# Routing in three parts, last scores in two bank pairs, statistics in pieces, expert 0 behind the ranking

### Which function is being tuned?

```python
x = x + attn(layernorm(x))          # 16 heads of 8; scores (1 + arccos(clip(cos)))**-3.2
x = x + xattn(ctx, layernorm(x))    # 8 heads of 64, 256 rotary context keys and 256 latent keys, softmax
x = x + ffn(layernorm(x))           # top-1 of 8 experts

def route(tokens, router_w):        # 2048 tokens, capacity = ceil(2048 / 8 * 1.25) = 320
    probs = softmax(tokens @ router_w.T)
    top1_idx, top1_prob = argmax(probs), max(probs)
    order = lexsort((-top1_prob, top1_idx))
    # position of a token in its expert's group, by falling probability
    keep = pos_in_group < capacity
    return where(keep, top1_idx, 0)   # a dropped token goes to expert 0
# y = relu(tokens @ W1[e] + b1[e]) @ W2[e] + b2[e], hidden size 512, all in float32
```

### Which lines change?

The steps from 1 to 5 stay a loop; the ones before and behind it are written out call by call in the order in which each engine had them. For the last batch, queries and latent keys are copied by ACT, the maxima are turned in two lots, and the scores alternate between `psS` and `psC`. From there on the ring has two banks. Statistics of the inputs become calls of their own, in pieces of four tiles, the denominator of the angle kernel is folded into the scale (`LOG_SCALE`), and many waits that another wait covers are left out. The routing runs over tiles 0 to 11, 12 to 13 and 14 to 15 in turn: each part is compared with itself, and the earlier tiles with the tokens of the new part. All four blocks of expert 0 stand behind the last matmul of the ranking.

```diff
+PARTS = ((0, 12), (12, 14), (14, 16))
...
 # ACT
+            def last_scores_exp(u):
+                act.wait_ge(scores_done, 8 * LAST + u + 1)
+                banks = psC if u % 2 else psS
+                act.activation(E[:, u, :, :, :].rearrange("p h c q -> p h (c q)"), banks[:, :, :], ACT.Exp,
+                               scale=XD ** -0.5).then_inc(exps_done, 1)
...
+            def top_row(part, k, name):
...
+                act.activation(prow[:, a * P:z * P], w[:, 0:(z - a) * P], ACT.Copy).then_inc(work_read[bank], 1)
...
 # DVE
+            router_logits(7)
+            logit_shift(0)
+            top_probability(0)
+            top_expert(0)
+            order_tile(0, 0, 12)
...
+            order_tile(11, 11, 12)
+            logit_shift(1)
+            top_probability(1)
+            top_expert(1)
+            order_later(12, range(0, 8), 12)
+            order_later(13, range(8, 12), 12)
+            order_tile(14, 12, 14)
+            order_tile(15, 13, 14)
+            logit_shift(2)
+            top_probability(2)
+            top_expert(2)
+            order_later(16, range(0, 8), 14)
+            order_later(17, range(8, 14), 14)
+            order_tile(18, 14, 16)
+            order_tile(19, 15, 16)
+            destinations()
+
             dve.wait_ge(y0_stored, 4)
...
+            def order_tile(i, j, end):
...
+                dve.scalar_tensor_tensor(eqd[:, i % 2, :], own, pj, tri, ALU.is_equal, ALU.mult)
+                if j > 0:
+                    dve.tensor_scalar(row[:, 0:j * P], prow[:, 0:j * P], pj, None, ALU.is_lt)
+                if j < end - 1:
+                    dve.tensor_scalar(row[:, (j + 1) * P:end * P], prow[:, (j + 1) * P:end * P], pj, None, ALU.is_le)
+                dve.drain()
+                dve.scalar_tensor_tensor(row[:, j * P:(j + 1) * P], own, pj, eqd[:, i % 2, :], ALU.is_lt, ALU.add)\
+                   .then_inc(g_ready, 1)
+
+            def order_later(i, tiles, first):
...
+                for k, j in enumerate(tiles):
+                    last = dve.tensor_scalar(G[:, i % 4, 2 * k * P:2 * (k + 1) * P], prow[:, first * P:(first + 2) * P],
+                                             pm[:, j:j + 1], None, ALU.is_le)
+                last.then_inc(g_ready, 1)
...
 # PE
+            def last_scores(u):
+                if u == 0:
+                    pe.wait_ge(v_stored, 2 * NB)
+                if u in (2, 4, 6, 7):
+                    pe.wait_ge(exps_done, 8 * LAST + u - 1)
...
+            rank_later(17, range(8, 14), 14)
+            rank_tile(18, 14, 16)
+            rank_tile(19, 15, 16)
+            hidden(0, 0)
+            hidden(0, 1)
+            hidden(0, 2)
+            hidden(0, 3)
+            outputs(0)
...
+            hidden(3, 3)
+            outputs(3)
...
-            for j in range(NT):
-                m, part = j // 8, j % 8 // 2
-                if j % 2 == 0 and part < 2:
-                    hidden(m, (2 * part, 2 * part + 1))
-                elif j % 2 == 0:
-                    outputs(m, (2 * part - 4, 2 * part - 3))
-                pe.wait_ge(g_ready, j + 1)
...
+            pe.wait_ge(work_read[0], RING_TOTALS[0])
             inputs(4)
```

More of the change, by code:

```diff
@@ L92 @@
 )
-def ring_uses():
[L97 to L106, removed]
+FILLS_AFTER = (
[14 rows of a table added]
+)
+def ring_uses():
+    uses, totals = {}, [0] * RING
+    steps = [(name, t + shift) for t in range(1, 6) for name, shift in FILLS_STEP if 0 <= t + shift < NB]
+    at, banks = 0, RING
+    for use in FILLS_BEFORE + tuple(steps) + FILLS_AFTER:
+        bank = at % banks
+        uses[use] = (bank, totals[bank])
+        totals[bank] += 1
+        at += 1
+        if use == ("mT", LAST):
+            at, banks = 0, 2
+    return uses, totals
+USES, RING_TOTALS = ring_uses()
 def wait(engine, sem, value):
@@ L360, in step @@
                 differences(t, 2)
-            for t in range(FIRST, LAST):
+            for t in range(1, 6):
                 step(t)
+            differences(6, 0)
+            differences(6, 1)
+            differences(6, 3)
+            differences(6, 2)
+            differences(7, 0)
+            differences(7, 1)
+            differences(7, 3)
+            differences(7, 2)
             pool.wait_ge(dest_ready, 1)
@@ new lines, in logit_exp @@
+            def logit_exp(part):
+                act.wait_ge(lg_sub[part], 1)
+                a, z = PARTS[part]
+                act.activation(probs[:, a:z, :], tmp8[:, a:z, :], ACT.Exp).then_inc(lg_exp[part], 1)
+            def top_row(part, k, name):
+                a = PARTS[part][0] + 4 * k
+                z = min(a + 4, PARTS[part][1])
+                bank, u, w = W(name, LAST)
+                act.wait_ge(work_filled[bank], u + 1)
+                act.activation(prow[:, a * P:z * P], w[:, 0:(z - a) * P], ACT.Copy).then_inc(work_read[bank], 1)
@@ L524, in step @@
                 inverse_sums(t - 2, 1)
-            for t in range(FIRST, LAST):
+            for t in range(1, 6):
                 step(t)
[L529 to L541, removed]
+            angle_tables(5)
@@ L561, in load_statistics, with load_variances @@
                     dve.bn_stats(st[:, t, :], xs[:, t, :] if t < NT else cx[:, t - NT, :])
-            def load_variances(first, last):
+            def load_variances(first, last, ready):
                 dve.drain()
@@ new lines, in selectors, with emptied, late_maxima_zeroed, late_maxima @@
+            def selectors():
+                dve.wait_ge(xattn_w_loaded, 240)
+                dve.tensor_copy(sel_s[:, :, :].rearrange("p a k -> p (a k)"), sel_f).then_inc(dve_consts, 1)
+            def emptied(name, n):
+                bank, u, _ = W(name, n)
+                dve.wait_ge(work_read[bank], u + 1)
+            def late_maxima_zeroed():
+                dve.memset(negm2[:, :, :], 0.0)
+            def late_maxima(m):
+                for k in (2 * m, 2 * m + 1):
+                    read, w = work(f"mx{k}", LAST)
+                    at = XD * (k % 2) + k // 4
+                    dve.tensor_reduce(out=negm2[:, k // 2 % 2, at:at + 1], in_=w, op=ALU.max, axis=AX, negate=True).then_inc(read, 1)
@@ new lines, in _ @@
+            sc, pm, ex, rank, base, valid, routed = (r16[:, n, :] for n in range(7))
+            tri = cst_s[:, C_TRI:C_TRI + P]
+            far = cst_s[:, C_FAR:C_FAR + NT]
+            x_norm(0)
+            x_turned(0)
+            projections(0, 1)
+            projections(0, 0)
+            square_sums(0)
+            x_statistics()
+            x_norm(1)
+            x_turned(1)
+            unit_heads(0)
+            head_halves(0)
+            projections(1, 1)
+            heads_turned(0, "qS", qT)
@@ new lines, in _ @@
+            heads_turned(0, "kS", kT)
+            clip(0, 0, 0)
+            projections(1, 0)
+            clip(0, 0, 1)
+            context_statistics(0)
+            clip(0, 1, 0)
+            context_statistics(1)
+            square_sums(1)
+            clip(0, 1, 1)
+            context_statistics(2)
+            x_norm(2)
+            clip(0, 2, 0)
+            context_statistics(3)
+            clip(0, 2, 1)
+            clip(0, 3, 0)
+            x_turned(2)
+            clip(0, 3, 1)
@@ new lines, in _ @@
+            context_variances()
+            unit_heads(1)
+            head_halves(1)
+            projections(2, 1)
+            heads_turned(1, "qS", qT)
+            heads_turned(1, "kS", kT)
+            clip(1, 0, 0)
+            projections(2, 0)
+            clip(1, 0, 1)
+            clip(1, 1, 0)
+            square_sums(2)
+            clip(1, 1, 1)
+            x_norm(3)
+            selectors()
+            context_norm(0)
+            clip(1, 2, 0)
+            context_turned(0)
+            rotary_keys(0, 3)
@@ new lines, in _ @@
+            maxima(5, 0)
+            clip(7, 1, 1)
+            maxima(5, 1)
+            values_normed(4, 1)
+            maxima(5, 4)
+            context_norm(6)
+            maxima(5, 2)
+            clip(7, 2, 0)
+            context_turned(6)
+            maxima(5, 3)
+            rotary_keys(6, 3)
+            maxima(5, 6)
+            rotary_keys(6, 2)
+            maxima(5, 7)
+            clip(7, 2, 1)
+            maxima(5, 5)
+            rotary_keys(6, 0)
+            maxima_turned(5)
@@ new lines, in _ @@
+            values_normed(5, 0)
+            head_outputs(6)
+            outputs_turned(6)
+            tokens_turned(4)
+            first_residual(6)
+            latent_norm(6)
+            latent_turned(6)
+            rotary_keys(6, 1)
+            rotary_sum(6)
+            queries(6, 1)
+            latent_keys(6, 0)
+            latent_keys(6, 1)
+            queries(6, 0)
+            maxima(6, 0)
+            maxima(6, 1)
+            values_normed(5, 1)
+            maxima(6, 4)
+            context_norm(7)
@@ new lines, in _ @@
+            maxima(6, 2)
+            context_turned(7)
+            maxima(6, 3)
+            rotary_keys(7, 3)
```

(257 more changed lines are left out.)

680 lines of the change are left out of this document (517 added, 163 removed), and 18 rows, old and new, of tables (FILLS_AFTER, FILLS_BEFORE).

### Where does the old version spend its time?

One profiled execution on the slowest core, in us unless ns is written; L12 is line 12 of the kernel. 1 busy time (PEld: TensorE's weight loads), 2 busy tenths in 40 slices (PEclk: granted clock), 3 DMA queues, 4 the chain that ended last, 5 costly groups with the idle time before them and its releaser, 6 DMA issues.

```text
span 707.4 us, 11961 instructions
## 1 busy us (share of the span) xinstructions
PE 561.7 (79%) x4646; PEld 329.3 (47%) x4646; DVE 526.3 (74%) x1128; ACT 493.7 (70%) x410; POOL 202.5 (29%) x169
## 2 busy tenths in 40 slices
PE   2425587699799889979979988997898857896994
PEld 0103143355255455544635544554454435664674
DVE  6796878978998998899898889767665238922441
ACT  1099778999999999999999999999811411112110
POOL 0074056008205603800740550280000000035144
PEclk9855557999999999999999999999998986968898
DMA  8600000000000000000000000000026000003500
GB/s 258 131 0 1 0 1 0 1 1 2 0 2 1 1 1 2 1 1 1 2 0 2 1 1 1 1 2 0 2 68 201 1 1 1 2 32 100 166 18 26
DMA packets 15529, 18.34 MB, mean 26 GB/s; under 512 B 1779, under 2 KB 11305, under 8 KB 15474
## 3 DMA queue, kind: packets, MB, share of 16 engines
q1 hardware_dynamic: 14034, 14.93, 7.4%
q0 software_dynamic: 1440, 2.65, 1.1%
HBM read 11.58 MB, written 6.60 MB: 26 GB/s over the span
## 4 chain that ended last, share of the span: by engine, by line
PE 32%; ACT 30%; DVE 23%; issue 5%; DVEq 4%; POOL 2%; PEld 1%; DMA 1%; SPq 0%; ACTq 0%; POOLq 0%; PEldq 0%
ACT L L455 5%; ACT L L461 5%; ACT L L471 5%; ACT L L477 4%; PE psS L1180 4%; ACT E L403 3%; PE psO L1191 3%; DVE X L677 3%; DVE ncol L705 3%; PE psW L1206 3%; DVE negm L794 2%; ACT X L443 2%; PE psW L1128 2%; PE psW L1046 2%; DVEq L692 2%
## 5 line engine op out<-in xcount | busy, mean ns | idle before, releaser
L352 POOL TENSOR_TENSOR L<-X,L 128x512 f32<-128x512 f32 x128 | 166.6, 1337 | 311.3 <-ACT X L443 311.3
L403 ACT ACTIVATE E<-psS 128x1024 f32<-128x1024 f32 x64 | 65.1, 1016 | 30.7 <-PE psS L1180 30.5
L794 DVE TENSOR_REDUCE negm<-psW 128x1 bf16<-128x512 f32 x128 | 81.6, 682 | 6.1 <-PE psW L1151 6.1
L677 DVE TENSOR_SCALAR X<-psC 128x1024 f32<-128x1024 f32 x64 | 77.8, 1216 | 9.1 <-PE psC L1067 7.1
L705 DVE TENSOR_REDUCE ncol<-L 128x8 f32<-128x2048 f32 x32 | 72.9, 2279 | 7.5 <-ACT L L477 7.4
L1180 PE MATMUL psS<-qf,kf 64*128 64x256 f32 x512 | 69.6, 392 | 0.0
L442 ACT ACTIVATE L<-X 128x2048 f32<-128x2048 f32 x32 | 60.8, 1900 | 5.6 <-PE psW L1078 5.4
L471 ACT ACTIVATE L<-L,cols 128x2048 f32<-128x2048 f32 x32 | 63.9, 1995 | 0.1
L1191 PE MATMUL psO<-E,V 128*32 128x256 f32 x1024 | 61.7, 381 | 0.0
L477 ACT ACTIVATE L<-L 128x2048 f32<-128x2048 f32 x32 | 61.0, 1908 | 0.6
L443 ACT ACTIVATE X<-X 128x2048 f32<-128x2048 f32 x32 | 60.6, 1895 | 0.0
(11 more groups left out here) (197 smaller groups left out, 1010.6 us busy)
## 6 DMA issues: line engine op xcount, KB each, us to landing
x_slots<-aoT SPq DMA_DIRECT2D x1, 2248.8 KB, 13.7
X<-in_w SPq DMA_DIRECT2D x1, 2048.0 KB, 9.8
L<-x_slots SPq DMA_DIRECT2D x7, 257.0 KB, 3.3
out_x<-L SPq DMA_DIRECT2D x4, 256.0 KB, 3.8
tok<-in_x SPq DMA_DIRECT2D x1, 896.0 KB, 6.1
kcs<-in_b SPq DMA_DIRECT2D x1, 512.0 KB, 3.3
L<-x_slots SPq DMA_DIRECT2D x7, 64.2 KB, 3.6
cst_s<-in_cst SPq DMA_DIRECT2D x1, 396.0 KB
```

The costliest lines, as they stand in the source:

```text
L352: last = pool.tensor_tensor(L[:, h, :, :], X[:, h, :, :], L[:, h, :, :], ALU.subtract)
L403: act.activation(E[:, u, :, :, :].rearrange("p h c q -> p h (c q)"), psS[:, :, :], ACT.Exp, scale=XD ** -0.5).then_inc(exps_done, 1)
L677: dve.tensor_scalar(X[:, 4 * g + 2 * pair:4 * g + 2 * pair + 2, :, :].rearrange("p a b c -> p (a b c)"), psC[:, :, :].rearrange("p a b -> ...
L794: dve.tensor_reduce(out=negm[:, k // 2 % 2, at:at + 1], in_=w, op=ALU.max, axis=AX, negate=True).then_inc(read, 1)
```

### How fast was the old version?

| what | value |
|---|---|
| median of three runs | 708.19 us |
| the profiled execution: its time, its span | 709.23 us, 707.4 us |
| busy: PE, DVE, ScalarE (ACT), POOL | 561.7, 526.3, 493.7, 202.5 us |
| last batch's scores begin / its weighted sums end | 543.40 / 572.07 us |
| router's first operation on DVE | 580.66 us |
| first comparison of the ranking | 590.71 us |
| first scatter on POOL | 629.07 us |
| expert 0's last copy on ACT | 648.88 us |
| first inputs of expert 1 turned on PE | 653.84 us |
| mean granted PE clock, 580 to 590, 600 to 610, 620 to 630 us | 0.50, 1.00, 0.50 |

### Faster or slower?

Change in run time: +2.9%.

The changed kernel took 728.17 us (median of 4 runs, 727.01 to 731.13) against 708.20 us before (4 runs, 706.66 to 708.83). The ratio is 1.0292, with a 95% interval of 1.0254 to 1.0330: it is 2.9% slower. The profiled execution took 729.3 us with a span of 727.5 us.

A forecast was written before the change was run, and what follows sets the result against it. It took the last 170 us as bound by PE, DVE, POOL's scatter beside expert 0, then PE in turn. Expert 1's inputs about 25 us later, with 3 us gained in the scores, made 22 us slower: 730 us, range 723 to 736.

The forecast's parts named there:

- Two more blocks, 21 us in the open: Behind the ranking: PE has four blocks of expert 0, not two, at 10.5 us each; 21 us added, scatter needing only 22.
- The additions of 4.3 us still follow: Behind expert 0: DVE's 4.3 us of additions still follow its blocks, and expert 1 waits for them.
- The ranks come later by 5 us, counted from the last logits: End of the ranking: the ranks are complete 5 us later than before, with DVE's comparisons ending some 8.5 us later.
- The comparisons: DVE's ranking: twelve shorter tiles plus 26 added comparisons of 256 columns take about 34.5 us where they took 31.
- their earlier start: Start of the ranking: transposing 12 tiles instead of 16, with ACT's copies overlapped, gains about 3 us.
- the two further rounds of softmax and choice: DVE's routing: two more rounds of some fifteen dependent small operations near 0.25 us each add 8 us.
- DVE's wait for PE's ranks: End of the ranking: the old wait of 4.06 us for PE mostly goes.
- about 25: Start of expert 1: its inputs would be ready about 25 us later than before.
- The ranking cannot start earlier in parts: Start of the ranking: no earlier start in parts, because every part's softmax stands behind the last batch's logits.
- 3 us gained in the scores: Last scores: the second bank pair removes PE's 3.3 us of waits for exponentials; 3 us gained after the second maxima turn.
- the calls ahead keep their work: Calls before the last scores: they keep their order and work, and nothing was expected there.
- The rival that it named: Restart at expert 1: scatter still sets it, four blocks hidden, 708 to 710 us; chances 0.03 faster, 0.02 within 0.3%.

### Why was the prediction right, and where its terms were off?

The forecast was 730 us, in a range of 723 to 736 us; 728.17 us were measured against 708.20 us before. The main cause is the one it named. The change puts all four blocks of expert 0 behind the last matmul of the ranking, where two of them used to run inside it. Expert 1 cannot start before they and the additions behind them are done. The additions began at 671.09 instead of 649.51 us, although POOL had issued its last scatter at 647.82 us. Moving the two blocks behind the ranking in the kernel before, and nothing else, made it 722.90 us, a ratio of 1.0194 to the kernel before, where the whole change has 1.0292. Putting them back among the ranking's matmuls in the changed kernel brought it to 714.70 us, a ratio of 1.0070. The smaller part of the loss is the routing in three parts: with one part, and expert 0 still behind the ranking, the changed kernel took 724.97 us, a ratio of 1.0198.

Below, "the tail" is the stretch from DVE's copy of the last logits to expert 1's first matmul, read from one trace of each kernel: 75.01 us before the change, 98.20 us after it.

Point by point:

- **Two more blocks, 21 us in the open.** Right. From the ranks to the additions 23.72 us passed before and 44.95 us after, 21.2 us more; a block takes 10.3 us at full clock. The scatter, 20 us long on POOL (628.52 to 648.79 us), used to hide two blocks and cannot hide four.
- **The additions of 4.3 us still follow.** Right: 4.29 us. What the forecast left out is 1.0 us gained at this place. Before, expert 1 also waited for its inputs' load behind the additions (649.51 to 655.40 us); after, the inputs were there, and 4.87 us passed.
- **The ranks come later by 5 us, counted from the last logits.** The size was wrong: they came 3.0 us later, 48.38 instead of 45.40 us behind the last logits. The comparisons were sized well, with 34.3 us where 34.5 were forecast. So was their earlier start, with 3.4 us for 3. The mis-sized term is the two further rounds of softmax and choice: 8 us forecast, 3.27 and 3.26 us measured, since of the fifteen small operations of a round most came 0.21 to 0.25 us behind the one before, but three came within 0.07 to 0.09 us, as did the first comparison behind the round. DVE's wait for PE's ranks fell from 4.06 to 0.68 us. The forecast's own 5 and 21 us make 26, and it went on with about 25, a slip of up to 1 us.
- **The ranking cannot start earlier in parts.** Right in the main, as all three parts stand behind the last batch's logits. What twelve tiles instead of sixteen gain at the start is 1.3 us (first comparison 6.90 against 8.21 us behind the logits); the other 2.1 of the 3.4 us came in the new kernel with one part too. Against that stand 6.5 us of further rounds and 3.3 us of further comparisons. With the routing in one part the tail was 8.5 us shorter (89.72 against 98.20 us), and where the two blocks were also put inside the ranking it was 6.4 us shorter (72.65 us with one part, 79.08 us with three).
- **3 us gained in the scores.** The second bank pair does gain that: 18.00 us from the first to the last exponential, against 21.20 us in the changed kernel with one pair for the last scores. The step that failed is the one beside it, that the calls ahead keep their work and nothing happens there beyond a second turn of the maxima. The nearest pair of traces is the changed kernel's and that of the kernel before with only the two blocks moved, whose code is the old one up to the ranking; their granted clocks are nearly the same up to the scores, but for 515 to 520 us. The first exponential came at 546.44 us in the changed kernel and at 544.04 us in the old order, 2.4 us later, and the last logits at 577.76 against 578.71 us: only 1 us was left at the logits. Part of the 2.4 us shows: 0.8 us arose between the first rough maxima and the copy of the turned maxima, where the second turn stands. Another 0.65 us came behind that copy, where the router's matmuls now wait 0.38 us for the bank that it reads and no longer run beside it. The remaining 0.9 us lay ahead of the first rough maxima (528.71 against 527.79 us), where DVE waited 4.17 us for PE instead of 0.49. From 515 to 520 us PE was busy throughout in both and had a granted clock of 0.66 in the changed kernel, 1.00 in the other. Whether the new order or the execution made that is open.

The forecast counted 2 us too much for the ranks and left out the 1 us gained at the additions, and on the other side, by the last comparison, it counted 2 us too much gain in the scores. These errors partly cancel, so that 728.17 us lies within 2 us of the 730 is in part luck; the 21 us of the two blocks are not. The rival that it named, a restart still set by the scatter with the blocks hidden, is excluded: DVE was idle for 43.37 us until expert 0's last copy, which came over 20 us behind POOL's last scatter.

On the comparisons of 256 columns the trace and the Trainium skill can be read together. A comparison of 256 columns lasted 0.35 us and one of 1536 columns 1.02 us, and in a row of twelve the short ones came every 0.27 us. The Trainium skill, in "VectorE: DVE Perf Modes", the section on the TRN2 errata, says that operations on SBUF pay a fixed extra latency per instruction, so that many small tiles pay it many times; the trace agrees. Its cycle table would give an estimate of (58 + 256 / 2) / 0.96 GHz = 0.19 us for the short one. The same section of the Trainium skill calls this row too low and puts the fixed term at about 150 cycles, by which the estimate is 0.29 us. Here the measured 0.35 us decides.

### What carries over to other kernels?

A stage that idles PE behind another engine is where independent matmuls are cheap. In the kernel before, the two blocks held the ranks back by 3.3 us (45.40 against 42.07 us behind the last logits) and saved 19.5 us behind them. Before such matmuls are taken out of a stage, ask what runs beside them at the new place and how long that lasts. Here a 20 us scatter hid two blocks of 10.3 us and not four. Before a stage is cut into parts, ask whether the first part can start before the last input is there. Here all parts stood behind the same input, and each further one added its round of 3.3 us to the path. The best version measured kept the two blocks inside the ranking and the routing whole, with everything else of the change: 705.66 us, a ratio of 0.9953 (0.9929 to 0.9977). Its tail is 2.4 us shorter than before (72.65 against 75.01 us), and 2.1 us of that lie ahead of the first comparison (8.22 against 10.32 us behind the last logits), where ACT now copies the turned row of probabilities.

### What did the runs show of the hardware?

- PE's granted clock in the ranking differed with PE's order. With only the rank matmuls PE was busy for 6.05 of 22 us (604 to 626 us) at 0.50, the lower of the two levels. Before, with two blocks inside, it was busy for 19.20 of 22 us (596 to 618 us) at 0.97. But a busy PE does not have the upper level at all times: before the change the clock fell to 0.50 between 616 and 618 us, after PE had been busy for 5.72 of 8 us (608 to 616 us), and it was 0.50 from 618 to 630 us though PE was busy for 11.89 of these 12 us. So the first four hidden matmuls behind the ranks ran at 0.50 in both kernels, in 3.78 us before (625.82 us) and 3.76 us after (625.97 us), where four at 1.00 take 1.88 us (638.38 us before the change). The change lost nothing at this place. The Trainium skill, "TensorE: Matmul & The Clock Gate", in its part on the clock gate, describes these two levels, 1.2 and 2.4 GHz, and the trace's rows agree.
- The granted clock differed between executions in stretches with the same work. From 30 to 50 us PE was busy for 5.85 us in the profiles of both the changed kernel and the one with the routing in one part, at a granted clock of 1.00 in the first and 0.51 in the second. Over all traces the last logits came between 576.88 and 582.19 us. That spread is larger than what the second bank pair brings, so stretches from a common event say more here than spans. That the clock alone makes the spread is not shown: one trace with a clock of 0.50 from 30 to 50 us had its last logits at 576.88 us.
- With PE at 0.50 the eight matmuls of an output tile of expert 0 took 2.08 us, with 1.00 they took 1.16 us, in the run with blocks 0 and 1 inside a ranking of three parts. In its ranking the clock stood at 0.78 on average from 590 to 626 us, with PE busy for 26.23 of 36 us.
